# Expert feed-forward of a gated layer: inner layer made with its index on partitions and its bias in the gelu, down product in plain float32

### Which function is being tuned?

```python
# hid = y @ Wo + bo          y: 2 x 1024 x 64, Wo: 64 x 256
route = jax.nn.sigmoid(x @ Wr + br)
max_prob = jnp.max(route, axis=1, keepdims=True)
max_ind = jnp.argmax(route, axis=1)
out = jnp.zeros_like(x)
for e in range(n_experts):                      # 8
    mask = (max_ind == e)[:, None].astype(x.dtype)
    y = jax.nn.gelu(x @ W1[e], approximate=False) @ W2[e]   # 256 -> 1024 -> 256
    out = out + mask * y
out = out * max_prob
# returned: x_before + out
```

### What does the change do?

The folded matrix is copied from PSUM to `t_all` as it is, in plain float32 and without GpSimd or DMA. For each tile VectorE copies its expert's matrix and the turned states. The inner layer is made with its own index on partitions (8 products with 64 rows each, 128 tokens as columns), so the 8 turns of it go. The bias rows are turned once into `b_col` and added in the gelu, which becomes 8 instructions a tile. The down product uses W2 as loaded, 8 plain float32 products in place of 24. All the high and low parts go. The folds come in another order, W2's loads are placed otherwise, and tile s+2's states are turned ahead of tile s's down product. Functions of the kernel before that are left out whole here: `split_fold`, `move_fold`, `x_hi_part`, `w2_hi_part`, `h_hi_part` and their low counterparts.

```diff
-FOLDS = [("bias", 0), ("fold", 0), ("fold", 1), ("bias", 2), ("fold", 2), ("fold", 3),
-         ("bias", 4), ("fold", 4), ("fold", 5), ("bias", 6), ("fold", 6), ("fold", 7)]
+FOLDS = [("fold", 0), ("bias", 0), ("fold", 1), ("fold", 2), ("bias", 2), ("fold", 3), ("fold", 4), ("fold", 5),
+         ("bias", 4), ("fold", 6), ("bias", 6), ("fold", 7)]
+BIAS_AT = [1, 4, 8, 10]
...
-        w_hi = sb("w_hi", [P, 4, 1024], F32R, [split_at])
-        w_lo = sb("w_lo", [P, 4, 1024], F32R, [split_at + 16384])
...
+        b_col = sb("b_col", [P, RE, FC], F32)
...
-        t_all = sb("t_all", [P, RE, 2, 2, 512], F32R, [top + RE * UNIT])
...
+        t_all = sb("t_all", [P, RE, 512], F32, [stage])
...
+        t_now = [sb(f"t_now{i}", [P, 512], F32, at) for i in range(2)]
+        yT_s = [sb(f"yT_s{i}", [P, P], F32, at) for i in range(2)]
+        bias_rows = sb("bias_rows", [P, 512], F32, at)
+        fh = [sb(f"fh_{i}", [P, FF], F32, [split_at + 16384 + (2 + i) * 4 * L]) for i in range(2)]
...
+            for e in range(3, 6):
+                load_w1(e)
             load_w2(0)
             store_x2(0)
             sp.wait_ge(ctxT_out, TT // 2)
...
+            load_w1(6)
             store_x2(1)
...
             load_w1(7)
...
+            load_w2(1)
+            load_w2(2)
             sp.wait_ge(rows_stored, 16 * 2 * NB)
             for i in range(XS):
                 sp.wait_ge(xs_in[i], 16)
             load_w2(3)
...
+            sp.wait_ge(folded, FIRST_FOLDS + 1)
+            for e in range(4, RE):
+                load_w2(e)
...
             def copy_fold(k):
+                what, e = FOLDS[k]
                 act.wait_ge(folded, k + 1)
...
+                if what == "bias":
+                    after(act, bias_turned, BIAS_AT.index(k))
+                act.copy(bias_rows[:] if what == "bias" else t_all[:, RE - 1 - e, :], bank(fold_bank(k)))\
+                    .then_inc(fold_out, 1)
+
+            def copy_bias(n):
+                e = 2 * n
+                act.wait_ge(bias_turned, n + 1)
+                turned = bank(fold_bank(BIAS_AT[n])).rearrange("p (k j r) -> p j k r", k=4, r=32)
+                for i in range(2):
+                    ins = act.copy(b_col[:, RE - 1 - e - i, :].rearrange("p (h k) -> p h k", h=2),
+                                   turned[:, 2 * i:2 * i + 2, :, 0])
+                ins.then_inc(bias_out, 1)
...
+            copy_fold(1)
+            copy_fold(2)
+            copy_bias(0)
+            for k in range(3, 6):
                 copy_fold(k)
...
+            copy_bias(1)
+            copy_fold(6)
+            act.activation(act_warm[:], ones[0:1, 0:1], ACT.Gelu)
+            copy_fold(7)
+            act.wait_ge(slots_done, 1)
+
+            def gelu_tile(s, place):
                 i = s % 2
                 act.wait_ge(up_done, s + 1)
...
+                after(act, down_done, s - 1)
+                for f in range(FC):
+                    ins = act.activation(fh[i][:, f * P:(f + 1) * P], psum[:, 2 * i + f // 4, f % 4 * P:f % 4 * P + P],
+                                         ACT.Gelu,
+                                         bias=b_col[:, bass.ds(place, 1), f:f + 1].rearrange("p e f -> p (e f)"))
+                    if f % 4 == 3:
+                        ins.then_inc(fh_out, 1)
+
+            gelu_tile(0, RE - 1)
             for s in range(TILES):
                 if s + 1 < TILES:
...
+                    gelu_tile(s + 1, place_of_expert(act, s + 1))
                 if FIRST_FOLDS + s < len(FOLDS):
                     copy_fold(FIRST_FOLDS + s)
...
+                if s in (1, 3):
+                    copy_bias(2 + s // 2)
...
+            def copy_weights(s, place):
+                if s < RE:
+                    dve.wait_ge(fold_out, max(FIRST_FOLDS, FOLDS.index(("fold", s)) + 1))
+                after(dve, up_done, s - 1)
+                dve.tensor_copy(t_now[s % 2][:], t_all[:, bass.ds(place, 1), :].rearrange("p e n -> p (e n)"))\
+                    .then_inc(t_copied, 1)
+
+            def copy_states(s):
+                dve.wait_ge(xs_turned, s + 1)
+                after(dve, up_done, s - 1)
+                dve.tensor_copy(yT_s[s % 2][:], turned_row(s)).then_inc(yT_copied, 1)
 
             def o_tile(s):
 
-                dve.wait_ge(w2_used, 2 * s + 2)
+                dve.wait_ge(down_done, s + 1)
                 after(dve, out_stored[s % 2], 16 * (s // 2))
                 stt(fo[s % 2][:], out_bank(s), prob_s[:, s:s + 1], xs[s % XS][:, 0:C], ALU.mult, ALU.add)\
                     .then_inc(fo_out, 1)
 
             for s in range(2):
-                x_lo_part(s)
-            for h in range(2):
-                h_lo_part(0, h)
-            dve.wait_ge(slots_done, 1)
+                copy_weights(s, place_of_expert(dve, s) if s else RE - 1)
+                copy_states(s)
             for s in range(TILES):
                 if s + 2 < TILES:
-                    x_lo_part(s + 2)
-                if s + 1 < TILES:
-                    place = place_of_expert(dve, s + 1)
-                    w2_lo_part(s + 1, place, 0)
-                    h_lo_part(s + 1, 0)
+                    copy_weights(s + 2, place_of_expert(dve, s + 2))
+                    copy_states(s + 2)
                 dve.wait_ge(xs_in[s % XS], 16 * (s // XS + 1))
                 o_tile(s)
-                if s + 1 < TILES:
-                    w2_lo_part(s + 1, place, 1)
-                    h_lo_part(s + 1, 1)
...
+            def turn_bias(n):
+                k = BIAS_AT[n]
+                pe.wait_ge(fold_out, k + 1)
+                for i in range(4):
+                    ins = pe.transpose(bank(fold_bank(k))[:, i * P:(i + 1) * P], bias_rows[:, i * P:(i + 1) * P],
+                                       ident[:])
+                ins.then_inc(bias_turned, 1)
...
             def turn_x(s):
                 pe.wait_ge(xs_in[s % XS], 16 * (s // XS + 1))
-                after(pe, x_lo_out, s - 1)
+                after(pe, yT_copied, s - 1)
                 after(pe, fo_out, s - 2)
                 pe.transpose(turned_row(s), xs[s % XS][:, C:], ident[:]).then_inc(xs_turned, 1)
 
-            def up(s, place):
+            def up(s):
+                pe.wait_ge(t_copied, s + 1)
+                pe.wait_ge(yT_copied, s + 1)
+                after(pe, fh_out, 2 * s - 2)
+                for f in range(4):
+                    for h in range(2):
+                        ins = pe.matmul(psum[:, 2 * (s % 2) + h, f * P:(f + 1) * P],
+                                        t_now[s % 2][half[h], f * P:(f + 1) * P], yT_s[s % 2][half[h], :],
+                                        start=True, stop=True)
+                ins.then_inc(up_done, 1)
+
+            def down(s, place):
+                after(pe, fo_out, s - 1)
                 if s < RE:
-                    for k, (what, e) in enumerate(FOLDS):
-                        if (what == "fold" and e == s) or (what == "bias" and e == s - s % 2):
-                            pe.wait_ge(fold_moved[k % 2], moves(k))
-                pe.wait_ge(x_lo_out, s + 1)
-                after(pe, fh_out, s - 1)
-                if s < len(FOLDS) - FIRST_FOLDS + 2:
-                    pe.wait_ge(fold_out, FIRST_FOLDS + max(0, s - 1))
-                i = s % 2
-                for h in range(2):
-                    pe.matmul(psum[:, 2 * i + h, :], yy_hi[i][:],
-                              t_all[:, bass.ds(place, 1), 0, h, :].rearrange("p e n -> p (e n)"),
-                              start=True, stop=False)
-                    ins = pe.matmul(psum[:, 2 * i + h, :], y1_lo[i][0:N + 2, :],
-                                    t_all[0:N + 2, bass.ds(place, 1), 1, h, :].rearrange("p e n -> p (e n)"),
-                                    start=False, stop=True)
-                ins.then_inc(up_done, 1)
-
-            def turn_h(s, h):
-                if h == 0:
-                    pe.wait_ge(fh_out, s + 1)
-                if s == 0 and h == 1:
-                    pe.wait_ge(probs_known, 1)
-                after(pe, fhT_lo_out, 2 * s - 1 + h)
-                for f in range(4):
-                    ins = pe.transpose(bank(4 + h)[:, f * P:(f + 1) * P],
-                                       fh[s % 2][:, (4 * h + f) * P:(4 * h + f + 1) * P], ident[:])
-                ins.then_inc(fh_turned, 1)
-
-            def down(s, q):
-                if q == 0:
-                    after(pe, fo_out, s - 1)
-                pe.wait_ge(fhT_lo_out, 2 * s + q + 1)
-                pe.wait_ge(w2_split, 2 * s + q + 1)
-                for f in range(4 * q, 4 * q + 4):
-                    w = slice((f % 4) * C, (f % 4 + 1) * C)
-                    ins = three(out_bank(s), (fhT_hi[:, f, :], fhT_lo[:, f, :]),
-                                (w2_part(w_hi, s, q)[:, w], w2_part(w_lo, s, q)[:, w]), f == 0, f == FC - 1)
-                ins.then_inc(w2_used, 1)
+                    pe.wait_ge(w2_in[s], 16)
+                for f in range(FC):
```

(84 more changed lines are left out.)

68 lines of the change are left out of this document (9 added, 59 removed).

### What does the profiler show before the change?

How to read it: one execution, slowest core, us unless ns; L and a number is a source line. 1 busy time by engine, 2 the same in 40 slices (tenths; PEclk the granted TensorE clock), 3 DMA queues, 4 the chain that set the end, 5 groups by cost and what they waited for, 6 DMA issues and landing times. The chain is left out here.

```text
span 784.9 us, 12562 instructions
## 1 busy us (share of the span) xinstructions
PE 744.9 (95%) x4313; PEld 478.2 (61%) x4313; DVE 430.2 (55%) x812; ACT 481.9 (61%) x665; POOL 217.7 (28%) x309
## 2 busy tenths in 40 slices
PE   7999999999999999999999999999999856799996
PEld 5778888887777887623333323323574444689895
DVE  4888777729966764084432202202357724668885
ACT  4432222446222325799999999999657333568884
POOL 6344444314533331230000000000002544534442
PEclk9999999999999999999999999999999788989999
DMA  8231111101124524115726409500354777542100
GB/s 242 47 69 41 54 53 53 54 1 39 42 81 161 147 41 58 25 24 112 132 103 88 80 1 232 82 10 1 123 180 163 176 199 213 137 134 65 45 19 6
DMA packets 56575, 69.38 MB, mean 88 GB/s; under 512 B 16946, under 2 KB 45018, under 8 KB 56520
## 3 DMA queue, kind: packets, MB, share of 16 engines
q1 hardware_dynamic: 49184, 62.32, 31.7%
q0 software_dynamic: 2576, 5.25, 2.3%
q10 hardware_dynamic: 4760, 1.08, 0.7%
HBM read 50.01 MB, written 14.55 MB: 82 GB/s over the span
## 5 line engine op out<-in xcount | busy, mean ns | idle before, releaser
L876 ACT ACTIVATE pexp<-psum 128x1024 f32<-128x1024 f32 x256 | 236.5, 1135 | 2.7 <-PE psum L1778 2.6
L863 ACT ACTIVATE hid<-psum,b_col 128x512 f32<-128x512 f32 x96 | 66.1, 689 | 162.7 <-PE psum L1686 124.5
L1791 PE MATMUL psum<-pexp,v_ones 128*32 128x512 f32 x1024 | 136.2, 604 | 0.4 <-ACT pexp L876 0.4
L1778 PEld LDWEIGHTS psum<-q_stack,k_stack 48*128 48x128 f32 x512 | 44.0, 183 | 114.7 <-ACT pexp L876 103.5
L1110 DVE SCALAR_TENSOR_TENSOR hl<-hid,scale_col,hh 128x341 fp32r<-128x341 f32 x192 | 104.7, 586 | 3.4
L1778 PE MATMUL psum<-q_stack,k_stack 48*128 48x512 f32 x512 | 106.1, 471 | 0.0
L1258 DVE TENSOR_SCALAR hh<-hid,scale_col 128x341 fp32r<-128x341 f32 x192 | 71.1, 412 | 57.4 <-ACT hid L863 40.2
L1384 DVE COPY yT<-psum 128x512 f32<-128x512 f32 x16 | 11.1, 691 | 123.5 <-PE psum L1791 123.5
L1686 PE MATMUL psum<-hh,w2h 128*128 128x512 f32 x192 | 76.4, 398 | 1.8 <-DVE hl L1110 1.8
L1686 PE MATMUL psum<-x_hi,w1h 128*128 128x512 f32 x192 | 77.1, 402 | 0.5 <-DVE x_lo L1124 0.5
L1686 PE MATMUL psum<-hh,w2l 128*128 128x512 f32 x192 | 75.0, 391 | 0.0
(11 more groups left out here) (270 smaller groups left out, 1241.6 us busy)
## 6 DMA issues: line engine op xcount, KB each, us to landing
raw<-in_L_cond_ew SPq DMA_DIRECT2D x32, 256.0 KB, 3.0
parts_d<-parts SPq DMA_DIRECT2D x8, 1024.0 KB, 4.1
w_raw<-in_L_ffn_W SPq DMA_DIRECT2D x8, 1024.0 KB, 8.4
w_all<-in_L_ffn_W SPq DMA_DIRECT2D x8, 1024.0 KB, 9.1
q_stack<-parts_d SPq DMA_DIRECT2D x48, 128.0 KB, 4.4
k_stack<-parts_d SPq DMA_DIRECT2D x48, 128.0 KB, 7.0
raw<-in_L_cond_sw SPq DMA_DIRECT2D x16, 256.0 KB, 3.4
t_all<-fold_hi SPq DMA_DIRECT2D x16, 256.0 KB, 3.8
```

The lines of the kernel that those rows point to most:

```text
L863: act.activation(hid[k % 4][:], bank(k % 4), ACT.Gelu_apprx_tanh, bias=b1_col[:, bass.ds(4 * q + k // 2, 1)]).then_inc(gelu_done, 1)
L876: act.activation(pexp[mt % 2][:, 2 * j:2 * j + 2, 512 * h:512 * h + 512], psum[:, 2 * r:2 * r + 2, :], ACT.Exp, scale=D ** -0.5)\
L1778: ins = pe.matmul(psum[:, 2 * r + lane, :], k_stack[i][rows, j, mt * P:(mt + 1) * P], q_stack[i][rows, j, 512 * h:512 * h + 512], start=Tr ...
L1791: ins = pe.matmul(psum[VW * j:VW * j + VW, 6 + h, :], v_ones[i][:, mt, j, :], pexp[mt % 2][:, j, 512 * h:512 * h + 512], start=(mt == 0), ...
```

### How long did it take before?

| | |
|---|---|
| time, median of 3 (lowest to highest) | 789.2 us (788.18 to 789.33) |
| the profiled execution, its time and its span | 786.71 us, 784.9 us |
| granted TensorE clock, mean over the span | 0.979 |
| TensorE busy | 744.9 us (95%) |
| ScalarE busy | 481.9 us (61%) |
| VectorE busy | 430.2 us (55%) |
| GpSimd busy | 217.7 us (28%) |
| moved by DMA | 69.38 MB |

### What happened to the run time?

Change in run time: -4.2%.

The changed kernel takes 754.73 us (median of 4, 753.09 to 756.33) against 788.69 us for the kernel before on the same chip (786.12 to 789.33): ratio 0.9575, 95% interval 0.9545 to 0.9605. The profiled executions have spans of 752.9 and 784.9 us, so the two traces account for 32.0 us.

A forecast was written before the change was run, and what follows sets the result against it. TensorE was taken to bound the steady stage, with the gain at the start: -12 (first result) - 13 (excess in later tiles) + 2 (steady tiles) = -23, so 766 us, 8 times in 10 between 752 and 782.

The forecast's parts named there:

- TensorE alone bounds a steady tile: Steady stage: TensorE busy 19.83 of 20 us at full clock, VectorE and ScalarE have slack, so their lost work pays nothing.
- A steady tile goes from 4.90 to 5.0 us, +2 us in all: Some 17 steady tiles: down product about 3.5 us, inner layer 0.9 to 1.8, plus turn and small waits; 5.0 taken.
- The row behind the 0.9: Inner layer at 0.9 us if row halves run side by side, suggested by four 48-row products of 512 columns in 0.73 us.
- The first result comes 12 us earlier: Start: without gathers issued behind fold splits, and without splits, turns and moves, first result near 635 instead of 647.2 us.
- Of 23.6 us excess in the tiles after the first, 13 us come back: 22 tiles after the first result: 131.4 against 107.8 us; four late folds, about 8 us, and some W2 waiting stay.
- The DMA moves as a cause: Start: moves of the split folds counted with splits and turns in the delay before the first result; no size of their own.
- The slow case, 6.2 us a tile and 794 us: 64-row products run one after another, earlier turn waits for gather and previous result: 30 us more against 25 less; slower 0.09.

### Why was the prediction right, and where it fell short?

The main cause of the 34 us (788.69 to 754.73) is that GpSimd no longer splits the folded matrices: the runs show it for 17 of them. In its program gathers of tile rows stood behind splits that waited for something later. With the twelve splits alone put back into the changed kernel, read by nobody, it took 772.05 us, 17 us more; with the same splits put behind the gathers it took 755.82 us. So it is their place and not their work.

The cause of the other half is not shown by a run. With the moves of the parts put back too it took 773.16 us, and the 15 us or so from there to the kernel before belong to the rest of the change. By the traces 2 us of them lie ahead of the first result and 8.5 us in the third and sixth tiles. There the kernel before has a wait that no run put back or took out: SyncE holds the moves of bias rows until a later fold is made (13.9 us for the last), and with them GpSimd's next split, the gather behind it and the parts that TensorE reads. That this is the cause there is argued from the trace, and the other order of the folds and of W2's loads is a rival left open. That the down product alone is not the gain is shown: changed by itself it made the kernel before 0.3% slower.

- **TensorE alone bounds a steady tile, so that work taken off ScalarE and VectorE pays nothing.** Right. With only the down product changed, VectorE's work fell from 16.89 to 2.62 us in a 20 us stretch, and the kernel took 790.37 us, 0.3% more than before. TensorE was busy 20.00 of 20 us, and a tile took the sum of its pieces on TensorE.
- **A steady tile goes from 4.90 to 5.0 us, +2 us in all.** The term was mis-sized, and its sign was wrong: 4.81 us. The inner layer takes 1.09 us where 0.9 to 1.8 was allowed, the down product 3.55 us as foreseen (3.5). The row behind the 0.9 already said less than twice the pace: its four products are float32r, which at the 0.12 us that one with 256 columns takes in the kernel before would be 0.96 us, and they took 0.67 us from start to start, a factor of 1.4; measured is 1.5. The rest of the sum was padding for small waits that did not occur. Against 5.0 us this is 22 x 0.19 = 4 us. Without the turns of the inner layer, 0.79 us a tile goes; plain float32 gives back 0.4 us. (The 4.90 us is one tile; the mean before is 4.96.) That the eight products share TensorE was needed for it: ordered half after half they took 1.64 us, and the kernel 766.63 us.
- **The first result comes 12 us earlier, since the gathers no longer stand behind splits.** Right: 13.4 us, 633.8 instead of 647.2. In the kernel before the first gather went 9 us after the token list was known. One part was missed, though it was small there: the splits also slowed VectorE's token list. With the splits alone back in the changed kernel, the step that lays out the lanes took 2.29 instead of 1.22 us; in the kernel before that step took 1.22 us and two later ones were slowed, and the list was known 1.5 us later than in the change.
- **Of 23.6 us excess in the tiles after the first, 13 us come back.** Right in kind and too small: 16.6 us. The excess that stays is 7.0 us, where about 10 were allowed for the late folds and W2's loads. W2's loads cost no wait at all. The excess was described as a spread of splits, turns and moves over the early tiles; nearly half of it was two stops, of 6.25 us for a gather and 4.56 us for moved parts, and work behind them at a low granted clock (0.60 and 0.69) added to it.
- **The DMA moves as a cause.** Adding them to the splits changed 772.05 into 773.16 us, within the spread of the runs, in that kernel, which lacks SyncE's wait for a later fold. In the kernel before they did matter: with the gathers put ahead it still had a stop of 4.06 us at the moved parts, and gained only 1% (780.16 us).
- **The slow case, 6.2 us a tile and 794 us.** It did not occur. Even with the products in a row a tile took 5.36 us, and no steady tile waited for its gather.

The sum in the traces is -13.4 - 16.6 - 2.0 (22 x 0.09) = -32.0 us, against -23 forecast. The range of 752 to 782 us held the result, but 11 us under the forecast and only 3 us above its lower end: the place of the gain was right, and each of the three terms came out better than forecast.

### What carries over to other kernels?

An engine that runs little of the time can still set the pace through the order of its queue: put the instruction that the critical engine needs (here the gather) ahead of any that waits for a later product. The same question goes to the queue that issues the moves: what does each one wait for? The order of gathers and splits alone took 16 us off the changed kernel with the split work still in it, and 1% off the kernel before. And plain float32 products are worth pricing against three float32r terms together with what the parts cost: here a turn of states and plain products took 3.72 us a tile, the same turn and the terms 3.12 us, and with W2's parts made once per expert the kernel took 746.52 us (ratio to before 0.946 instead of 0.958).

### What did the runs show of the hardware that was not expected?

- A VectorE instruction with two inputs, 128 x 1024, took 1.22 us alone and 2.29 us beside GpSimd's splits; GpSimd's cast of 128 x 512 went from 0.61 to 1.60 us.
- A wait of TensorE can cost more than itself: behind waits of 2.66 and 3.37 us a down product took 5.40 instead of 3.62 us, at a granted clock of 0.70 and 0.68. Behind a wait of 2.10 us, with splits and moves back, it took 3.72 us.
- A gather landed 8.6 us after its issue while the DMA share was 0.97, against a median of 3.3 us.
- Two 64-row products on different halves of the rows overlap only in part: eight take 1.09 us alternating and 1.64 us in a row, with 128 columns in plain float32.
- A gelu of 128 x 1024 in one instruction took 1.03 us before; as eight of 128 x 128 with a bias column it takes 2.17 us. The finer form doubles ScalarE's time for it, which stayed hidden here.
